# Positive attention sums copied out of PSUM by ScalarE in every group, no longer by VectorE

**Trace summary.** The page is one execution under the profiler, slowest core; times in us unless marked ns, Lnnn a source line. Parts: engine busy times, 40 slices in busy tenths (PEclk is TensorE's granted clock), DMA queues, the critical chain, the costliest instruction groups (busy, mean ns, idle before and its releaser), DMA issues.

```text
span 730.0 us, 20497 instructions
## 1 busy us (share of the span) xinstructions
PE 597.9 (82%) x8864; PEld 567.6 (78%) x8864; DVE 614.9 (84%) x1217; ACT 560.0 (77%) x640; POOL 65.7 (9%) x22
## 2 busy tenths in 40 slices
PE   3478888888677898989887798979787898989890
PEld 3477888778677798989887798979787798979790
DVE  2899998999858889898969989788969888898973
ACT  1788896896577797798787797888787797979760
POOL 0000011030100100202010100202010100202020
PEclk9799999999998899999999899999999899999995
DMA  5999999998741010000001010000001010100000
GB/s 136 411 409 407 344 361 354 324 359 280 251 128 31 1 31 2 30 3 31 2 2 31 1 32 2 31 2 31 2 2 31 2 31 1 40 7 17 2 16 17
DMA packets 40973, 76.51 MB, mean 105 GB/s; under 512 B 23088, under 2 KB 23088, under 8 KB 40880
## 3 DMA queue, kind: packets, MB, share of 16 engines
q1 hardware_dynamic: 40880, 75.18, 29.5%
HBM read 74.07 MB, written 1.09 MB: 103 GB/s over the span
## 4 chain that ended last, share of the span: by engine, by line
DVE 35%; PE 28%; ACT 11%; issue 9%; POOL 7%; DMA 5%; SPq 2%; DVEq 0%; POOLq 0%; ACTq 0%
PE ps L1016 23%; ACT steps L1109 10%; POOL small L678 7%; DVE edges L1428 7%; DVE edges L1439 7%; DVE mask L1266 5%; DVE sums L618 4%; DMA mask<-in_adjT_dram 3%; DMA stage<-in_adjT_dram 2%; DVE steps L1396 2%; PE ps L1063 1%; DVE small L655 1%; DVE stage L1342 1%; DVE vals L1327 1%; DVE sums L652 1%
## 5 line engine op out<-in xcount | busy, mean ns | idle before, releaser
L1016 PE MATMUL ps<-vals,edges 128*128 128x130 f16 x8192 | 536.0, 223 | 80.4 <-DVE edges L1428 33.8
L1016 PEld LDWEIGHTS ps<-vals,edges 128*128 128x128 fp8e4 x8192 | 505.9, 98 | 102.7 <-issue 33.1
L1109 ACT ACTIVATE steps<-srow,cols 128x1024 fp8e4<-128x1024 f32 x464 | 493.2, 1138 | 10.5 <-DVE edges L1439 10.5
L1428 DVE SCALAR_TENSOR_TENSOR edges<-steps,mask 128x512 uint32<-128x512 uint32 x256 | 175.3, 685 | 24.1 <-PE ps L1016 18.3
L1439 DVE TENSOR_TENSOR edges<-steps,mask 128x512 uint32<-128x512 uint32 x240 | 164.4, 685 | 16.1 <-PE ps L1016 15.5
L678 POOL TENSOR_TENSOR small<-small,halfneg 128x8 f32<-128x8 f32 x16 | 65.0, 4064 | 654.9 <-DVE small L671 654.9
L1266 DVE TENSOR_SCALAR mask<-mask 128x1024 uint8<-128x1024 int32 x82 | 55.7, 685 | 1.6 <-DMA mask<-in_adjT_dram 1.5
L644 ACT ACTIVATE sums<-sums,pcur 128x512 f32<-128x512 f32 x16 | 11.7, 731 | 43.9 <-DVE sums L637 43.8
L618 DVE SCALAR_TENSOR_TENSOR sums<-ps,cols,sums 128x130 f32<-128x130 f32 x128 | 36.7, 343 | 3.2 <-ACT sums L606 2.5
L1266 DVE TENSOR_SCALAR mask<-stage 128x1024 uint8<-128x1024 int32 x46 | 31.5, 686 | 8.6 <-DMA stage<-in_adjT_dram 8.5
L1396 DVE TENSOR_SCALAR steps<-srow,cols 128x1024 fp8e4<-128x1024 f32 x48 | 35.8, 745 | 0.1
(11 more groups left out here) (84 smaller groups left out, 262.0 us busy)
## 6 DMA issues: line engine op xcount, KB each, us to landing
mask<-in_adjT_dram SPq DMA_DIRECT2D x82, 512.0 KB, 6.7
stage<-in_adjT_dram SPq DMA_DIRECT2D x46, 512.0 KB, 6.7
srow<-row_scratch SPq DMA_DIRECT2D x11, 512.0 KB
x<-in_x_dram SPq DMA_DIRECT2D x4, 256.0 KB, 4.1
out_dram<-x SPq DMA_DIRECT2D x8, 128.0 KB, 2.1
row_scratch<-proj SPq DMA_DIRECT2D x11, 4.0 KB
wall<-in_W_dram SPq DMA_DIRECT2D x6, 16.0 KB, 2.1
sums<-in_a_dram SPq DMA_DIRECT2D x4, 0.5 KB, 2.0
```

What stands on the lines that cost most here:

```text
L1016: last = nc.tensor.matmul(sums, lhs, vals[:, t, part::2, :], start=t == 0 and b % 3 == 0, stop=t == NB - 1, skip_group_check=True)
L1109: last = nc.scalar.activation(m.steps[:, c % TRING, u, :], m.srow[:, g % 2, :], ACT.Relu, scale=-K, bias=d_column(g, last_layer)[:, t:t + ...
L1428: nc.vector.scalar_tensor_tensor(edges32[:, slot(g, c, 0, first)], steps32[:, tslot], EDGE_WORD, mask, ALU.bitwise_xor, ALU.bitwise_and).t ...
```

**Timings so far.**

| what | value |
|---|---|
| median of 3 runs | 730.29 us (729.64 to 735.27) |
| profiled execution, its own time | 731.9 us |
| its span in the trace | 730.0 us |
| busy PE (matmul) | 597.9 us, 82% |
| busy DVE | 614.9 us, 84% |
| busy ACT | 560.0 us, 77% |
| granted PE clock, mean share of full speed | 0.945 |
| chain that ended last, by engine | DVE 35%, PE 28%, ACT 11%, issue 9% |

**Reference program.**

```python
Wh = x @ W                                       # layer 2: h = x
e = (Wh @ a1)[:, None] + (Wh @ a2)[None, :]      # 4096 x 4096
e = leaky_relu(e, slope)
scores = where(adj > 0, e, very_negative)
h = softmax(scores, axis=1) @ Wh                 # then elu, but not in layer 2
x = layernorm(x + h)
```

**Modification.** In layers 1 to 3 the copies of the positive sums move from DVE, where they stand right behind the edges of the next group's chunk 0, to ACT, where they stand behind its steps of the next group's chunk 1 (`EVACUATE_AT = 1`). Layer 0 has them on ACT already. The combining stays on DVE: bank 0 behind the edges of chunk 0, bank 1 between the halves of chunk 1, bank 2 behind chunk 1.

```diff
 # ACT, in its loop over the chunks c of a group, behind steps(l, g, c, ...)
-                        if first and g >= 1 and c == EVACUATE_AT:
-                            evacuate(nc.scalar.copy, act, m, epi, g - 1)
+                        if not (first and g == 0) and c == EVACUATE_AT:
+                            evacuate(nc.scalar.copy, act, m, epi, l * WG + g - 1)
 # DVE, finish(): at == 0 is behind both edge halves of chunk 0
                 if not first and at == 0:
-                    evacuate(nc.vector.tensor_copy, dve, m, epi, k)
                     combine_sums(nc, dve, m, epi, k, w, us, (0,))
```

**Estimate beforehand.** DVE was taken to set the pace at a group's turn, with PE idle for 1.45 us. Eight turns at 0.5 us gave 4 us, four with projections nothing: 726.3 us, range 721.5 to 731.5 us.

**Outcome.** The kernel now needs 0.77% less time.

The changed kernel takes 725.09 us (median of 20 runs, 719.39 to 730.41) against 730.24 us before (median of 20 runs, 726.12 to 737.28). The ratio is 0.9923 with a 95% interval of 0.9896 to 0.9950: 5.6 us less (0.0077 x 730.24), and between 3.7 and 7.6 us by the interval. (The ratio is the one on record with its interval; the two medians alone give 0.9929.)

The account below looks back on a forecast made before the run.

Parts of the forecast that it names:

- That not all of the copying would come back: At the twelve turns, not all of the 1.36 us taken off DVE returns, since combining also needs the old group's negative sums.
- Turns inside the last layer, 0.6 us to win: Turn without projections: first negative bank complete near 641.8 us, combining began at 642.39 us, so 0.6 us to win.
- Three turns into a new layer, priced at 0.5 us each: At a layer's start, three of the eight turns without projections, each taken to win 0.5 us.
- Four turns with projections, priced at nothing: Two each in layers 1 and 2: negative sums came last and the copies cost nothing, so no gain expected.
- Group 0 to 1, priced at 0.5 us: Turns from group 0 to 1, among the eight without projections, each taken to win 0.5 us.
- ACT's extra time off the path: ACT's delay of 1.4 us per turn should vanish in its waits behind the turns, while PE and DVE combine and normalise.
- The strongest case against: ACT late at four turns with projections and three at a layer's start, copies of 1.37 us on the path: 740 us.
- the sum of 4 us: Total gain forecast: 0.5 us at each of eight turns, nothing at the four with projections.

**Why the prediction was right in its time and wrong in its parts.**

The forecast of 726.3 us and its range of 721.5 to 731.5 us hold the measured 725.09 us. The main cause of the gain is that DVE no longer copies before it combines, and so starts to combine earlier at each of twelve turns, by 7.1 us in sum; in the two traces 4.8 us of it were left at the end, beside 5.6 us (3.7 to 7.6) in the times. With the copies moved at the three turns into a new layer alone the kernel came to 0.9941 of the time before (0.9909 to 0.9974), with them moved at the other nine alone to 0.9944 (0.9913 to 0.9975).

**That not all of the copying would come back: right.** The copies held DVE for 15.4 us, and 7.8 us turned into waiting before the combining. The next releaser at most turns inside a layer is PE's negative sums. With ACT's copies cut to 6 elements of a bank, DVE still began to combine 1.34 us after it began the negative half at the last layer's turns, against 1.34 to 1.35 us with full copies.

**Turns inside the last layer, 0.6 us to win: right at the turn, lost behind it.** The forecast had PE's first negative bank complete near 641.8 us, 1.3 us after DVE began the negative half, and this is where DVE began to combine. The interval fell from 1.89 to 1.35 us, but the granted PE clock fell to 0.50 behind both of these turns and the group ended 0.5 us later. With full copies on ACT this happened at both turns in both traces (the changed kernel's, and that of the kernel with only the nine inner turns moved); with the copies on DVE, or short, the clock stayed at 1.00 there in all three traces. Why it fell there was not settled: PE's longest idle time before it was 1.25 us, shorter than the 1.45 us of before, and it was 1.25 us with the short copies too, where no fall followed.

**Three turns into a new layer, priced at 0.5 us each: wrong at the turn.** I took them to be like the others. But the old group's negative sums are already there (PE's products end at 224.15 us, DVE combines at 225.24): without the copies DVE combines 0.60 us after it began the negative half, the time of that half alone, so all of 1.28 us comes back, 2.3 us more than forecast at the three (3 x 0.78). PE waited there for DVE's edges at two of these turns (0.72 us before its next products) and for ACT's copy at the third (0.92 us). Most of this was lost again further on in the group: behind the turns into layers 2 and 3 a fall of the clock let DVE wait 1.13 and 1.06 us for PE. From turn to turn the three kept 1.27, 0.27 and 0.11 us in the two traces, 1.65 us in sum. That this is near the 1.5 us forecast is luck: the forecast had neither the 1.28 us nor the loss.

**Four turns with projections, priced at nothing: wrong.** I read from the chain that PE's block of 96 matmuls ended (478.64 us) just as the combining began (478.70), and took this for the negative sums coming last. But the last half in that block need not be complete: the last chunk goes bank by bank, and bank 0 is done after 6 of the half's 16 matmuls. Reckoned as for the last layer's turns, from the slot that PE freed at 476.81 us and 22 matmuls of 0.058 us, it was done near 478.1 us. DVE was copying up to the combining, and 0.34 to 0.35 us came back. A further 0.21 us is held by ACT, which copies behind its steps of chunk 1; with short copies the interval fell from 1.55 to 1.34 us. Behind one of these turns, ahead of layer 2, another 1.6 us came, where a fall of the clock went away; it did so in all three traces with ACT's copies there (40.65 us, against 42.24 and 42.26 us with DVE's).

**Group 0 to 1, priced at 0.5 us:** 0.35 and 0.36 us in layers 1 and 2, where PE's sums end the wait (2.56 us with full copies, 2.56 us with short ones). In layer 3 it was 0.13 us, with a wait beside it that varies by over 2 us from trace to trace.

**ACT's extra time off the path: right.** Its waits before the exponential fell from 43.9 to 23.8 us, and DVE's waits for ACT's steps before positive edges stayed at 4.0 us. The strongest case against, 1.37 us on the path at seven turns, did not come: at the three into a layer ACT had begun to copy before DVE began the negative half, and at the four with projections it cost 0.21 us each of what could have been won.

The Trainium skill's "PSUM — Partial Sum Buffer" (Specifications) quotes that ScalarE and VectorE can access PSUM in parallel at full bandwidth as long as they do not collide in a bank. The trace agrees: while ACT copied from the positive banks (224.46 to 225.57 us at one turn) DVE combined from the negative ones (from 225.24 us), and a combining took 344 ns in the mean, after 343 ns before.

So the sum of 4 us came near the measured 5.6 us (3.7 to 7.6) in part by luck: its terms were too small at seven turns, and falls of the clock between the turns, which it did not have at all, took back more than they gave.

**What to carry to other kernels.**

Work that is taken off an engine comes back only up to the next releaser of what stands behind it: 7.1 of 15.4 us here, all of it where the engine alone set the pace (1.28 of 1.28 us) and 27 to 43% (0.35 and 0.55 of 1.28 us) at most turns where another engine's result was due shortly after. What is won at one place has to be followed to the next like place: of 1.28 us at the turns into layers 2 and 3, 0.27 and 0.11 us were left one group later, since a fall of the clock had moved to where DVE needs PE. Price each kind of turn from its own rows, since a turn that looks alike in the code can have another engine in front. A chain that jumps from one engine to another at nearly the same moment shows a tie, and the second candidate (here the engine's own preceding copy) has to be looked at as well.

**What was not expected of the hardware.**

That falls of the clock keep their places from trace to trace of different kernels, and differ with the engine that makes copies of 1.15 us a turn: behind the turns into layers 2 and 3 DVE's wait for PE was 0.94 to 1.13 us in six of six stretches with the copies on ACT and at most 0.18 us in four of four with them on DVE. Why a fall comes at one place and not at the other is open.

Two profiled executions of kernels with the same layer 0 stood 6.0 us apart when that layer ended (230.68 and 224.64 us). The clock may be part of it, which was not shown: between 60 us and that point it was below 0.9 in 20 windows of 1 us in the one and in 12 in the other. A gain of 5.6 us cannot be read from the spans of two executions; the intervals at the turns repeat to 0.02 us in nearly all cases.
